# Attention kernel: where the box-distance passes and ScalarE's logarithm stand in a pair of tiles

**Trace summary.** How to read it: one execution, slowest core, us unless ns; L and a number is a source line. 1 busy time by engine, 2 the same in 40 slices (tenths; PEclk the granted TensorE clock), 3 DMA queues, 4 the chain that set the end, 5 groups by cost and what they waited for, 6 DMA issues and landing times. The chain is left out here.

```text
span 1357.5 us, 50726 instructions
## 1 busy us (share of the span) xinstructions
PE 1048.3 (77%) x18018; PEld 863.0 (64%) x18019; DVE 1067.9 (79%) x1953; ACT 826.6 (61%) x1507; POOL 752.5 (55%) x1020
## 2 busy tenths in 40 slices
PE   1399999999999999999999775376562999999500
PEld 1277777777777777777777564144342788888500
DVE  6589888988888898988898497854454788888588
ACT  5577777777777777777777334233331565666373
POOL 3455555555555555555555265577775577777600
PEclk9699999999999999999999955588896999999955
DMA  3311111111111111111111062021111322222074
GB/s 99 159 45 40 34 38 34 38 34 38 34 39 34 38 35 37 36 37 38 36 38 29 19 204 73 29 68 51 51 51 44 89 89 88 84 84 78 18 231 139
DMA packets 113455, 84.21 MB, mean 62 GB/s; under 512 B 17123, under 2 KB 107236, under 8 KB 113268
## 3 DMA queue, kind: packets, MB, share of 16 engines
q1 hardware_dynamic: 104692, 66.57, 17.9%
q0 software_dynamic: 8704, 16.87, 3.5%
HBM read 51.96 MB, written 32.45 MB: 62 GB/s over the span
## 5 line engine op out<-in xcount | busy, mean ns | idle before, releaser
L561 ACT ACTIVATE mapped_values<-ring_psum 128x512 f32<-128x512 f32 x256 | 152.8, 597 | 108.8 <-PE ring_psum L667 99.1
L301 POOL TENSOR_TENSOR logits<-logits,inverse_sums 128x512 f32<-128x512 f32 x128 | 136.6, 1088 | 129.4 <-DVE inverse_sums L511 129.4
L1121 POOL DMA_INDIRECT results_dram<-e_y,e_numbers x144 | 170.2, 1182 | 66.9 <-DVE e_y L1092 42.2
L667 PE MATMUL ring_psum<-value_map_parts,ctxT_parts 128*64 128x512 bf16 x1536 | 177.1, 380 | 0.0
L398 DVE TENSOR_TENSOR keys_and_queries<-ring_psum,bias_cols 128x512 f32<-128x512 f32 x256 | 159.0, 681 | 2.8 <-PE ring_psum L653 2.8
L1147 ACT ACTIVATE e_hidden<-e_up_psum,up_biases 128x256 f32<-128x256 f32 x288 | 112.8, 474 | 79.2 <-PE e_up_psum L1185 58.0
L1274 POOL DMA_INDIRECT slots_dram<-s_rows,s_index x128 | 129.4, 1011 | 54.1 <-issue 49.9
L490 DVE TENSOR_REDUCE row_maximum<-scores_and_gates_psum 128x8 f32<-128x512 f32 x128 | 82.5, 685 | 68.6 <-PE scores_and_gates_psum L681 66.8
L651 PE MATMUL ring_psum<-xT_parts,key_query_weight_parts 128*128 128x128 bf16 x512 | 94.5, 223 | 46.3 <-DVE keys_and_queries L398 43.3
L667 PEld LDWEIGHTS ring_psum<-value_map_parts,ctxT_parts 128*64 128x64 bf16 x1536 | 89.3, 110 | 64.0 <-issue 0.8
L721 PE MATMUL out_psum<-mapped_values,probs_turned_sb 128*64 128x128 f32 x2048 | 125.9, 276 | 0.7 <-ACT probs_turned_sb L556 0.7
(11 more groups left out here) (215 smaller groups left out, 3205.9 us busy)
## 6 DMA issues: line engine op xcount, KB each, us to landing
e_rows<-slots_dram SPq DMA_DIRECT2D x72, 129.0 KB, 2.1
c_results<-results_dram SPq DMA_DIRECT2D x16, 512.0 KB, 3.8
gate_sides_dram<-gate_sides SPq DMA_DIRECT2D x1, 4800.0 KB, 14.8
gate_sides_tile<-gate_sides_dram SPq DMA_DIRECT2D x256, 18.8 KB
x_tile<-in_x SPq DMA_DIRECT2D x64, 64.0 KB, 1.8
ctxT_tile<-in_ctxT SPq DMA_DIRECT2D x64, 64.0 KB
key_centres<-key_table_dram SPq DMA_DIRECT2D x64, 64.0 KB, 3.9
x_again<-in_x SPq DMA_DIRECT2D x64, 64.0 KB
```

What stands on the lines that cost most here:

```text
L301: pool.tensor_tensor(z[:, u, heads, :], z[:, u, heads, :], inv[:, u, heads].unsqueeze(2).to_broadcast([P, HP, S]), ALU.mult).then_inc(p_s, 1)
L561: act.activation(vp[:, n // 2, n % 2 * K4:(n % 2 + 1) * K4, :], ring[n % 3][:, :, :], ACT.Copy).then_inc(ve_s, 1)
L667: mm = pe.matmul(out, cT[:, u, cpart, toks], bmap[:, bpart, e * HP * P + n % 2 * BANK:e * HP * P + (n % 2 + 1) * BANK], start=(k == 0), st ...
L1121: pool.indirect_dma_start(results, bass.IndirectOffsetOnAxis(idn[:, q, k:k + 1], 0), y[:, q, k, :], None, bounds_check=2 * T * P - 1, oob_ ...
```

**Starting point.**

| what | value |
|---|---|
| profiled execution, its own time | 1359.29 us |
| span in the trace | 1357.5 us |
| busy: PE, DVE, ACT, POOL | 1048.3, 1067.9, 826.6, 752.5 us |
| one pair in the steady stretch, row maximum at 385.61 us to that at 407.91 us | 22.30 us |
| ACT table load of one function (line 592 or 528) | 1.28 us |
| exponential of a tile (line 592), logarithm of a pair (line 528) | 1.06 us, 0.42 us |
| DVE bn_stats, bn_aggr, and the gap between them | 0.28, 0.18, 0.16 us |
| DVE gating multiply, sum | 1.22, 1.22 us |

**Computes.**

```python
delta_x = log(clip(abs((cx - cx.T) / w), 0.001))      # delta_y alike, delta_w and delta_h from sizes
emb = concat([sin(100 * pos), cos(100 * pos)])          # pos: the four deltas of each token pair
g = relu(einsum('bnmd,hd->bhnm', emb, Wg) + bg)
a = einsum('bhqd,bhkd->bhqk', q, k) / sqrt(64)
mn = softmax(log(clip(g, 1e-6)) + a)                    # computed as max(g, 1e-6) * exp(a), then normed
out = einsum('bhqk,bhkd->bqhd', mn, v) @ Wo.T + bo
```

**Patch.** In each odd tile the three fraction passes move from the end of DVE's tile to before the gating multiply, and ACT takes the logarithm before the exponential, not after it. The clip of a pair moves from before the odd tile's keys to the end of the even tile. In every tile bn_stats moves ahead of the subtraction of the maximum; bn_aggr stays behind it. The amounts of data and the operations are the same.

```diff
@@ -382,11 +382,13 @@
                 dve.tensor_tensor(side[:, 2, f, :, 0:256], kf[:, f % 2].rearrange("p h (m g) -> p g (h m)", g=NB),
                                   side[:, 0, f, :, 0:256], ALU.subtract).then_inc(klo_s, 1)
 
-            def norm_stats(t, u, i):
+            def tile_stats(t, u, i):
                 dve.wait_ge(x_ld[u], 16 * (i + 1))
                 if not early(t, 2):
                     dve.wait_ge(xn_s, t - 1)
                 dve.bn_stats(st6[:, u, :], xt[:, u, :]).then_inc(stats, 1)
+
+            def mean_of(t, u):
                 dve.wait_ge(stats, 2 * t + 1)
                 hold(dve, w["held_dve"])
                 dve.bn_aggr(mv[:, u, :], st6[:, u, :]).then_inc(stats, 1)
@@ -470,7 +472,8 @@
             side_low(1)
             gate_side(2)
             for t in range(2):
-                norm_stats(t, t, 0)
+                tile_stats(t, t, 0)
+                mean_of(t, t)
             side_low(2)
             gate_side(3)
             side_low(3)
@@ -488,17 +491,19 @@
                     heads = slice(half * HP, (half + 1) * HP)
                     dve.wait_ge(sc_s, 2 * t + 1 + half)
                     dve.tensor_reduce(mx[:, heads].rearrange("p (b k) -> p b k", b=2), sc_ps[:, 2 * half:2 * half + 2], X, ALU.max).then_inc(mx_s, 1)
+                if not beyond(t + 2 if isinstance(t, int) else t):
+                    tile_stats(t + 2, u, i + 1)
                 dve.wait_ge(mx_s, 2 * t + 2)
                 if not early(t, 2):
                     dve.wait_ge(pT_s, 2 * (t - 1))
                 dve.tensor_tensor(z[:, u, :, :].rearrange("p (b k) m -> p b k m", b=NB), sc_ps,
                                   mx[:, :].rearrange("p (b k) -> p b k", b=NB).unsqueeze(3).to_broadcast([P, NB, NB, S]), ALU.subtract).then_inc(sub_s, 1)
-                if not (isinstance(t, int) and t + 2 >= T):
-                    norm_stats(t + 2, u, i + 1)
-                if u == 1 and exists(i + 2):
-                    clip(i + 2)
+                if not beyond(t + 2 if isinstance(t, int) else t):
+                    mean_of(t + 2, u)
                 if not last:
                     keys_out(t + 1)
+                if u == 1 and exists(i + 2):
+                    fractions(i + 2)
                 dve.wait_ge(exp_s, t + 1)
                 dve.wait_ge(g_s, t + 1)
                 zg = z[:, u, :, :].rearrange("p h (m g) -> p (h m) g", g=NB)
@@ -511,8 +516,8 @@
                 dve.reciprocal(inv[:, u, :], total[:, :]).then_inc(inverted, 1)
                 if not first:
                     add_out(t - 1, 1 - u, i - 1 + u)
-                if u == 1 and exists(i + 2):
-                    fractions(i + 2)
+                if u == 0 and exists(i + 2):
+                    clip(i + 2)
 
             run_pairs(dve, T, body, TAIL)
             add_out(T - 1, 1, T // 2 - 1)
@@ -588,6 +593,8 @@
                     turned_out(t + 1, 1 - u)
                 if not first:
                     probs_out(t - 1)
+                if u == 1 and exists(i + 2):
+                    logs(i + 2)
                 act.wait_ge(sub_s, t + 1)
                 act.activation(z[:, u, :, :], z[:, u, :, :], ACT.Exp, scale=DK ** -0.5).then_inc(exp_s, 1)
                 if u == 0:
@@ -595,8 +602,6 @@
                         waves(i + 1)
                     if exists(i + 2):
                         squares(i + 2)
-                elif exists(i + 2):
-                    logs(i + 2)
                 values_out(t)
 
             run_pairs(act, T, body, TAIL)
```

**Effect.** Faster: a run takes 2.5% less time than it did.

The changed kernel took 1325.72 us, against 1359.65 us for the kernel before in the same comparison: ratio 0.9748, 95% interval 0.9731 to 0.9765, about 34 us less. The profiled execution took 1325.69 us, with a span of 1323.9 us.

The account below looks back on a forecast made before the run. The prediction took TensorE as bounding the attention, stopped only by its wait for DVE before the last key map. Per pair 1.1 us gained less 0.3 us lost, times 31 pairs, is 25 us: 1335 us, range 1320 to 1352.

Parts of the forecast that it names:

- What TensorE waits for: Attention, before the last key map: TensorE waits for DVE to free the PSUM bank, 1.40 us in each of 31 pairs.
- The sum: Attention, per pair: 1.1 us gained, 0.3 us lost; 0.8 us times 31 pairs is 25 us.
- bn_stats: DVE, both tiles: moved ahead of the subtraction it hides its gap, 0.16 us odd, 0.15 us even.
- The passes and the clip: DVE before the keys: moving the passes frees 0.73 us in the even tile, the clip 0.42 us in the odd.
- The new wait: Odd tile: passes delay gating 1.3 to 1.9 us; TensorE waits 0.1 to 0.7 us per pair, partly covered.
- The exponential: ACT, odd tile: behind the logarithm it ends about 0.3 us before the passes, so should not hold the gating.
- The other side: Odd tile: passes still taking 2.8 us make probabilities over 1.5 us late per pair; about 1370 us; slower 0.08.

**Why the prediction was right, and where its terms were off.**

**The main cause.** The change took 34 us off because DVE comes to the keys earlier in every tile, so that TensorE no longer waits for the PSUM bank ahead of its last key map. From the start of these key maps to the gates TensorE took 4.57 us per pair of tiles, and now takes 2.86: 1.7 us less. DVE's later gating gave 0.5 us of that back, and a pair went from 22.30 to 21.10 us. Most of it can be had from one move: with bn_stats moved ahead of the subtraction and nothing else, the kernel took 1330.4 us, 29 of the 34 us.

**What TensorE waits for (right, its price too low).** The prediction took TensorE's wait for the keys as the only thing to be won, at 1.40 us per pair, and forecast 1335 us in a range of 1320 to 1352. The wait is what went. The gain lies in the attention alone: from its last output (774.8 us before, 740.8 us now) to the end of the span it is 582.7 and 583.1 us. Measured was 1.20 us per pair, where 0.8 was forecast; over at most 31 pairs that is 37 us, of which 34 show in the time, as the first two and the last three intervals between pairs gained less (0.2 to 0.9 us each). The 1.40 us itself was 43.3 us over 31 pairs, and two things were wrong with it. About 5.1 of the 43.3 us are a single wait near the start, and the idle time of a matmul's row leaves out some 0.17 us of each stop, twice per pair. By the starts of the stages the wait cost 1.7 us.

**The sum (wrong as written).** The terms that it names are 0.5, 0.73 and 0.15 us, 1.38 us together, yet it booked 1.1 us as gained and 0.3 us as left, and no row stands behind that remainder. None stayed: in the even tile it is DVE that now waits for the keys' matmuls, 0.19 us. With 1.38 us gained and 0.3 us lost the same working would have given about 1326 us, but partly by luck, since the wait, bn_stats and the new wait were all booked too small.

**bn_stats (mis-sized, the largest miss among the terms).** It was booked at 0.15 us per tile, the gap between bn_stats and bn_aggr. With it moved alone, the time from the row maximum to the keys fell by 0.47 us in the even tile (3.12 to 2.65) and by 0.55 us in the odd one (3.47 to 2.92): nearly all of its own 0.28 us vanish too, since the subtraction starts 1.33 to 1.42 us after the row maximum without it in between, and 1.40 to 1.42 us with it. A slot in which an instruction is almost free was taken for one in which it costs its length.

**The passes and the clip (real, but not needed for most of it).** They were booked as the main terms, 0.73 and 0.42 us. Without bn_stats they brought 25.9 us, so they do work. But these terms and bn_stats draw on the same 1.7 us, and so don't add: 29.0 and 25.9 alone, 33.9 together. How they divide between passes and clip was not tried.

**The new wait (right in kind, booked too low).** The passes ahead of the gating were to take 1.3 to 1.9 us and cost TensorE 0.1 to 0.7 us per pair, booked at 0.3 after cover. From the first pass to the gating it took 1.61 us, and TensorE lost 0.5 us by the starts of its stages. Its weight loads stood idle at two places: 0.25 us ahead of the probabilities' second half, and 0.33 us ahead of the context's key maps, as POOL splits the context only after its scaling. The second place was not foreseen.

**The exponential (missed by little).** It was to end about 0.3 us before the passes and not to hold the gating. It ends 0.02 us after them, and holds the gating by about 0.12 us. How much hangs on the order on ACT shows when only the logarithm is put back behind the exponential: 1362.5 us, slower than before.

**What is not the cause.** The change also removes one ACT table load of 1.28 us per pair. With bn_stats moved alone that load is still there and 29 us are won; with two more loads per pair in the changed kernel the time is 1340.1 us, still 19 us below before, and those 14 us come from ACT freeing a value bank late. The Trainium skill, "ScalarE: Activation LUTs", section "Table sets: the hidden batching unit", says that a logarithm followed by an exponential needs one load, as a set holds both. Here the measurement decides otherwise: the odd tile shows a load ahead of each (414.91 and 416.64 us), 1.28 us apiece, so the saving is between the two exponentials and not between logarithm and exponential. Whether a shared set would bring time in this kernel was not tried.

**The other side (not come about).** It said that at 2.8 us in the new place the passes would make the kernel slower, about 1370 us. They were not that slow. But with the logarithm late the gating came 1.22 us later than in the changed kernel, which is about what such passes would have done, and the whole gain was gone, at 1362.5 us.

**What to carry to other kernels.**

When one engine waits for another at a single point, look at each instruction that the other does between its input and that point, and ask not only how long it is but whether there is a place where it overlaps: a short independent instruction between a reduction and the operation that reads its result cost 0.07 us of its 0.28 us at most here. Work that has to go somewhere on the busy engine can go behind the point where the other engine waits, but its new place has a path too; measure that path's slack before filling it (here 0.5 us per pair were overdrawn, and another 1.22 us per pair cost 37 us in all). Terms that shorten the same wait don't add, so try each alone before keeping all. And size a wait by the starts of the stages around it: the idle time in the matmul's row was 0.87 and 0.48 us, where the stages were 1.05 and 0.66 us longer, and a sum over the whole run can hold one long wait that no pair repeats.

**What the runs showed of the hardware that was not expected.**

The same DVE instructions change length with what POOL does. The three fraction passes (128 x 256, float32, in SBUF) took 0.42, 0.29 and 0.43 us with POOL idle, and 0.53, 0.40 and 0.56 us beside POOL's short 128 x 128 operations. In their old place the first two took 1.18 and 1.02 us beside POOL's scaling of 128 x 512; the clip went from 0.42 to 1.13 us when it moved next to that scaling. The third took 0.43 us in the old place, and there it was POOL's short operations beside it that were longer (0.35 and 0.52 us, elsewhere 0.29 and 0.43). DVE's row maxima (1.29 us, from PSUM) kept their length beside the scaling, and the gating (1.22 us, one operand from PSUM) beside the short operations. The Trainium skill, "SBUF — State Buffer", section "Who interferes with whom", says that a DVE instruction with two SBUF inputs contends with a POOL instruction that reads SBUF, while tensor_reduce never does. The clip, the first and the third pass have two SBUF inputs and the row maximum is a tensor_reduce: their lengths agree. The second pass reads one tensor only and went from 0.29 to 1.02 us all the same.

This also explains why the passes were cheaper in their new place: between the keys and the gating POOL has only its short operations, and in the old place it had the scaling.
